# Joined changes in the distances, the key loads and the feed-forward's weights of a gated cross-attention block

### What does this kernel compute?

```python
x = x + tanh(g_xattn[0]) * align(ctx, layernorm(x))
x = x + tanh(g_ffn[0]) * transformer_moe(layernorm(x))
x = x + tanh(g_xattn[1]) * cross(layernorm(x), ctx, ctx, mask)
x = x + tanh(g_ffn[1]) * fp4_ffn(layernorm(x))

def align(a, b):       # pairwise distances, dynamic time warping, path
    D = sqrt(max(|a|^2 + |b|^2 - 2 a.b, 0))             # 1024 x 512
    R[i, j] = D[i, j] + min(R[i-1, j], R[i, j-1], R[i-1, j-1])
    out[j] += a[i]     # for each (i, j) on the path traced back through R
# transformer_moe: causal self-attention (16 heads of 16), then a mixture of
#   experts: top 2 of 8, capacity 512, gelu(h @ W1) @ W2
# cross: 16 heads of 16, softmax of masked q.k * 4, output projection
# fp4_ffn: w_down(silu(w_gate h) * (w_up h)), inner width 704; weights and rows
#   of each product pass through
def fp4_quant_dequant(x):              # blocks of 16 along the last dim
    scale = maximum(max(|xb|) / 6, 1e-12)
    idx = searchsorted(_MID, |xb / scale|)
    return _GRID[idx] * sign(xb) * scale
```

### What was edited?

Three parts are changed together.

*Distances and key tiles.* The k of a cut are grouped so that a bank takes as many tiles as fit in 512 columns (10, 8, 6, 5, 4, 4), 40 groups in all. A group has one closing matmul, which reads the same `rows_j` piece once for each tile. PE's order is now: tiles of groups 0 and 1, row norms, tiles of group 2, three closes, then group by group. DVE and ACT read their tile at its place in the bank; PE waits for the first tile of the group behind the one that left the bank. `KEEP` is 5.

*Key loads.* The loads of steps 1 to 3 move from `load_first` to the start of `load`.

*Feed-forward weights.* A new class `FfnWeights` loads the raw weights in the route's block, quantises them on DVE and ACT (DVE takes the three operations that POOL had), turns them on PE into banks that ACT copies out, and spills them to DRAM (`wgu_d`, `wd_d`), all beside POOL's scatters. SP's last wait there is for the spill. `fp4_ffn` only reads them back: its first block issues four loads and waits for none; the tanh joins the layer norm, and PE waits for the weights behind its first turn.

```diff
-KEEP = 3
+KEEP = 5
...
+        groups, place = [], {}
+        for q, (a, z) in enumerate(cuts):
+            per = 512 // (z - a)
+            for k0 in range(0, RB, per):
+                ks = range(k0, min(k0 + per, RB))
+                for k in ks:
+                    place[q * RB + k] = (len(groups), (k - k0) * (z - a))
+                groups.append((q, ks))
+        first_of = [q * RB + ks[0] for q, ks in groups]
...
+                def tiles(g):
+                    q, ks = groups[g]
+                    a, z = cuts[q]
+                    if g >= 4:
+
+                        n = first_of[g - 3]
+                        if n > RB:
+                            pe.wait_ge(rectified, n - RB)
+                        else:
+                            pe.wait_ge(clipped, n)
+                    for k in ks:
+                        c = place[q * RB + k][1]
+                        for h in range(DH):
+                            for b in range(B):
+                                nc.tensor.matmul(ps[g % 4][32 * b:32 * b + 32, c:c + z - a], ctxT[:, b, h, k:PADI:RB],
+                                                 xnT[:, h, b * S + a:b * S + z], start=(h == 0 and k == ks[0]), stop=False,
+                                                 tile_position=(0, 32 * b), skip_group_check=True)
+
+                def close(g):
+                    q, ks = groups[g]
+                    a, z = cuts[q]
+                    row = rows_j[:, a:z]
+                    nc.tensor.matmul(ps[g % 4][:, 0:len(ks) * (z - a)], share[:, :],
+                                     ap_of(row, 0, [row.ap[0], [0, len(ks)], [1, z - a]]), start=False, stop=True,
+                                     skip_group_check=True).then_inc(prod, 1)
+
+                tiles(0)
+                tiles(1)
                 for b in range(B):
                     pe.wait_ge(squared, b + 1)
...
+                tiles(2)
                 pe.wait_ge(told, 16)
                 pe.wait_ge(jnormed, 1)
-                for n in range(4):
-                    close(n)
-                for n in range(4, len(cuts) * RB):
-                    tiles(n)
-                    close(n)
+                for g in range(3):
+                    close(g)
+                for g in range(3, len(groups)):
+                    tiles(g)
+                    close(g)
...
                      ones[:, 0:NH * self.keys].bitcast(BF16)).then_inc(self.came, 16)
+    def load(self, sp):
+        n2 = self.units
         for p in range(1, NG):
             self.load_step(sp, p)
-
-    def load(self, sp):
-        n2 = self.units
         for p in range(NG, STEPS):
...
+    def solo_scale(self, dve, n):
+
+        self.scale(dve, n)
+        nc, (src, dst, r, w, i) = self.nc, self.at(n)
+        dve.wait_ge(self.inverted, n + 1)
+        nc.vector.tensor_tensor(self.blocks(self.v[0:r, i, 0:w]), self.blocks(src), self.wide(self.inv, r, w, i),
+                                ALU.mult).then_inc(self.divided, 1)
+        dve.wait_ge(self.signed, n + 1)
+        sgn = self.blocks(self.sgn[0:r, i, 0:w])
+        nc.vector.tensor_tensor(sgn, sgn, self.wide(self.amax, r, w, i), ALU.mult).then_inc(self.sscaled, 1)
+
+    def solo_finish(self, dve, n):
+        self.grade(dve, n)
+        nc, (src, dst, r, w, i) = self.nc, self.at(n)
+        dve.wait_ge(self.graded, n + 1)
+        dve.wait_ge(self.sscaled, n + 1)
+        nc.vector.tensor_tensor(dst, self.hi[0:r, i, 0:w], self.sgn[0:r, i, 0:w], ALU.mult).then_inc(self.done, 1)
...
+        srcs = [self.dr[:, 0, :], self.dr[:, 1, :], w2[:, 0:half], w2[:, half:2 * half],
+                self.wr[0:self.last, FPAD - 1, :, :].rearrange("p i k -> p (i k)")]
+        self.q = Quantizer(nc, nm, [(x, x) for x in srcs], half, 1)
...
+    def store(self, sp):
+        sp.wait_ge(self.kept, FPAD)
+        sp.dma_start(self.wd_d[:, 0:FPAD - 1, :], self.wd[:, 0:FPAD - 1, :]).then_inc(self.stored, 16)
+        sp.dma_start(self.wd_d[0:self.last, FPAD - 1, :], self.wd[0:self.last, FPAD - 1, :]).then_inc(self.stored, 16)
+        sp.wait_ge(self.kept, len(self.banks))
+        sp.dma_start(self.wgu_d, self.wgu[:, :, :, :]).then_inc(self.stored, 16)
+        sp.wait_ge(self.stored, 48)
+
+    def vector(self, dve):
+        q = self.q
+        dve.wait_ge(self.got, 80)
+        for n in range(len(q.jobs)):
+            q.solo_scale(dve, n)
+            if n:
+                q.solo_finish(dve, n - 1)
+        q.solo_finish(dve, len(q.jobs) - 1)
...
+    def tensor(self, pe):
+        for n, (jobs, r, wide, parts, dst) in enumerate(self.banks):
+            pe.wait_ge(self.q.done, jobs)
+            if n >= 2:
+                pe.wait_ge(self.kept, n - 1)
+            for src, c, k, m in parts:
+                last = self.nc.tensor.transpose(self.ps[n % 2][0:k, c:c + m], src,
+                                                self.ident[0:m, 0:m])
+            last.then_inc(self.turned, 1)
...
+                sp.dma_start(gate[:], ap_of(d["g_ffn"], 0, [[0, P], [1, 2]])).then_inc(gated, 16)
+                sp.dma_start(wgu[:, :, :, :], wgu_d).then_inc(came, 16)
+                sp.dma_start(wd[:, 0:FPAD - 1, :], wd_d[:, 0:FPAD - 1, :]).then_inc(came, 16)
+                sp.dma_start(wd[0:last, FPAD - 1, :], wd_d[0:last, FPAD - 1, :]).then_inc(came, 16)
...
+            layer_norm(nc, e1, x_sb, xn, "ff", tanh)
...
             turn_x(0)
+            pe.wait_ge(came, 48)
```

More of the change, by code:

```diff
@@ L343, in _ @@
             def _(pe):
-                def tiles(n):
-                    (a, z), k = cuts[n // RB], n % RB
-                    if n >= 4 + RB:
-                        pe.wait_ge(rectified, n - 3 - RB)
-                    elif n >= 4:
-                        pe.wait_ge(clipped, n - 3)
-                    for h in range(DH):
-                        for b in range(B):
-                            nc.tensor.matmul(ps[n % 4][32 * b:32 * b + 32, 0:z - a], ctxT[:, b, h, k:PADI:RB],
-                                             xnT[:, h, b * S + a:b * S + z], start=(h == 0), stop=False,
-                                             tile_position=(0, 32 * b))
-                def close(n):
-                    a, z = cuts[n // RB]
-                    nc.tensor.matmul(ps[n % 4][:, 0:z - a], share[:, :], rows_j[:, a:z], start=False,
-                                     stop=True).then_inc(prod, 1)
-                for n in range(4):
-                    tiles(n)
+                def tiles(g):
[23 more added lines that the diff above has]
+                tiles(1)
                 for b in range(B):
@@ L396, in _ @@
                 for k in range(RB):
-                    dve.wait_ge(prod, k + 1)
-                    nc.vector.tensor_scalar(stage[0][:, 0:WIDTHS[0], k], ps[k % 4][:, 0:WIDTHS[0]], norms[:, k:k + 1], 0.0, ALU.add,
+                    g, c = place[k]
+                    dve.wait_ge(prod, g + 1)
+                    nc.vector.tensor_scalar(stage[0][:, 0:WIDTHS[0], k], ps[g % 4][:, c:c + WIDTHS[0]], norms[:, k:k + 1], 0.0, ALU.add,
                                             ALU.max).then_inc(clipped, 1)
@@ L496, in rectify @@
                                 act.wait_ge(stored[j], 16)
-                    nc.scalar.activation(stage[q % 2][:, 0:z - a, k], ps[n % 4][:, 0:z - a], ACT.Relu,
+                    nc.scalar.activation(stage[q % 2][:, 0:z - a, k], ps[g % 4][:, c:c + z - a], ACT.Relu,
                                          bias=norms[:, k:k + 1]).then_inc(rectified, 1)
@@ L1476, with route @@
 FULL = 1 << 16
-def route(nc, d, h2T, hn, xs, slots, gates, sent):
+def route(nc, d, h2T, hn, xs, slots, gates, sent, ffn):
     with ExitStack() as es1:
@@ L1524, in _ @@
                                  zeros[:, :, :]).then_inc(cleared, 16)
+                ffn.load(sp)
+                ffn.store(sp)
             @block.gpsimd
@@ L1552, in _ @@
                                  stop=True).then_inc(counted, 1)
+                ffn.tensor(pe)
             @block.scalar
@@ L1846, in moe @@
                              scale=vecs[:, 0, :], bias=vecs[:, 1, :])
[L1847 removed]
+            route(nc, d, h2T, hn, xs, slots, gates, sent, FfnWeights(nc, es1, d, wgu_d, wd_d, ident))
         experts(nc, d, y_sb, ident, vecs, xs, ys, slots, gates, came)
```

163 lines of the change are left out of this document (60 added, 103 removed).

### Where does the old version spend its time?

One profiled execution on the slowest core, in us unless ns is written; L12 is line 12 of the kernel. 1 busy time (PEld: TensorE's weight loads), 2 busy tenths in 40 slices (PEclk: granted clock), 3 DMA queues, 4 the chain that ended last, 5 costly groups with the idle time before them and its releaser, 6 DMA issues. The chain is left out here.

```text
span 2556.8 us, 37341 instructions
## 1 busy us (share of the span) xinstructions
PE 1810.9 (71%) x12012; PEld 1047.7 (41%) x12076; DVE 1589.8 (62%) x6659; ACT 961.8 (38%) x1796; POOL 264.1 (10%) x239
## 2 busy tenths in 40 slices
PE   6999830394727888852596950699999999814875
PEld 3776520142625555442264640334343343313553
DVE  4479999898657888731010112767767777266984
ACT  1355432352004666620110200256666666512331
POOL 2000000000000000004000022000000000034652
PEclk8555555697868999975798985699999999956997
DMA  3011110234010000002505016222222220010000
GB/s 118 28 59 55 60 59 26 65 130 154 2 63 9 2 10 10 2 17 102 177 17 181 25 47 138 55 55 42 35 62 42 42 42 1 1 34 1 1 0 33
DMA packets 92069, 127.89 MB, mean 50 GB/s; under 512 B 11624, under 2 KB 69410, under 8 KB 90750
## 3 DMA queue, kind: packets, MB, share of 16 engines
q1 hardware_dynamic: 74196, 95.99, 13.6%
q10 hardware_dynamic: 14640, 22.28, 2.5%
q0 software_dynamic: 3072, 7.53, 1.0%
HBM read 85.41 MB, written 41.24 MB: 50 GB/s over the span
## 5 line engine op out<-in xcount | busy, mean ns | idle before, releaser
L1195 DVE CUSTOM_DVE_ANT_0 xam_junk<-xam_s,xa_mask_q 128x512 bf16<-128x512 f32 x512 | 339.6, 690 | 151.0 <-PE xam_s L1100 150.0
L1268 ACT ACTIVATE xam_exp<-xam_s 128x512 f32<-128x512 f32 x512 | 301.4, 598 | 184.9 <-PE xam_s L1134 129.6
L1100 PE MATMUL xam_s<-xa_kT,xa_qT 96*128 96x512 bf16 x512 | 201.5, 396 | 16.5 <-DVE xam_max L1195 13.1
L1131 PE MATMUL xam_s<-xa_qT,xa_kT 99*128 99x512 bf16 x512 | 196.7, 384 | 9.1 <-ACT xam_exp L1268 8.9
L1134 PE MATMUL xam_s<-xa_mask_k,identb 128*128 128x512 bf16 x452 | 172.2, 381 | 0.0
L353 PE MATMUL ps_d<-xnT,ctxT 128*32 128x112 f32 (+4 forms) x3168 | 158.0, 348 | 10.0 <-ACT stage L497 8.8
L430 DVE TENSOR_TENSOR_SCAN cost<-m,cost,dist_chunk 128x33 f32<-128x33 f32 x576 | 164.2, 285 | 0.2 <-issue 0.2
L1195 DVE CUSTOM_DVE_ANT_0 l0m_junk<-l0m_s,l_tri_q 128x128 bf16<-128x128 f32 (+3 forms) x256 | 118.7, 488 | 43.0 <-PE l0m_s L1100 40.3
L359 PE MATMUL ps_d<-rows_j,share 4*128 4x112 f32 (+4 forms) x396 | 140.6, 456 | 0.8 <-ACT rows_j L469 0.8
L1717 PE MATMUL ex_up<-ex_xT,ex_w 128*128 128x512 f32 x256 | 121.3, 634 | 25.6 <-DVE ex_xT L1749 13.4
L1147 PE MATMUL xam_o<-xam_exp,xa_vt 128*32 128x512 f32 x1024 | 137.2, 605 | 0.0
(11 more groups left out here) (329 smaller groups left out, 3601.7 us busy)
## 6 DMA issues: line engine op xcount, KB each, us to landing
xa_kT<-keys_d SPq DMA_DIRECT2D x96, 128.0 KB, 4.6
dist_chunk<-dist SPq DMA_DIRECT2D x36, 264.0 KB
values_d<-kv_values SPq DMA_DIRECT2D x16, 512.0 KB, 2.7
ex_w<-L_ffn_W ACTq DMA_DIRECT2D x8, 1024.0 KB, 18.8
ex_w<-L_ffn_W SPq DMA_DIRECT2D x8, 1024.0 KB, 16.2
xa_mask<-mask_BxSxS_ik SPq DMA_DIRECT2D x4, 2048.0 KB, 11.6
xa_vt<-values_d SPq DMA_DIRECT2D x16, 512.0 KB, 6.6
keys_d<-kv_keys SPq DMA_DIRECT2D x16, 384.0 KB, 2.5
```

Source lines behind the costliest of these rows:

```text
L1100: nc.tensor.matmul(ps1[n % 2][:, 0:w], qT[0:STK, slot(g, h), qt * P:(qt + 1) * P], kT[0:STK, slot(g, h), f * 512:f * 512 + w], start=True, ...
L1131: nc.tensor.matmul(o[:, q0:512], kT[:, slot(g, h), kt * P:(kt + 1) * P], qT[:, slot(g, h), q0:512], start=True, stop=False)
L1195: nc.vector.tensor_tensor_reduce(junk[:, n % NJ, 0:w], ps1[n % 2][:, 0:w], heads.bias_q(g, qt, f), 1.0, NEG * 4, ALU.add, ALU.max, mx[:, g ...
L1268: nc.scalar.activation(ebuf[at % NE][:, q0:512], ps2[at % 2][:, q0:512], ACT.Exp).then_inc(exped, 1)
```

### How fast was the old version?

| | us |
|---|---|
| median of 3 runs | 2556.68 |
| lowest, highest | 2555.08, 2559.41 |
| profiled execution: its own time | 2558.81 |
| its span, first to last instruction | 2556.8 |
| mean granted clock of TensorE in the span | 0.801 of full speed |

### Faster or slower?

Run time went down by 4.7%.

The changed kernel takes 2435.07 us (median of 4 runs, 2431.78 to 2436.49) against 2555.88 for the kernel before: a ratio of 0.9527, 95% interval 0.9515 to 0.954, or 121 us less. The forecast was 2449 in a range of 2432 to 2476: the direction and most of the terms held, and the gain was 11 us larger than forecast. One run of the kernel before that the first experiments are set against took 2831.31 us at a mean granted clock of 0.663; it is left out of every ratio.

A forecast was written before the change was run, and what follows sets the result against it. VectorE and TensorE were each busy for most of the span, neither full: a chain of stages with different limits. Terms of -30.6 (distances), -7 (key buffers), -20.1 (key loads) and -52 (feed-forward weights) sum to -110: 2449 us, range 2432 to 2476.

The forecast's parts named there:

- Part B: Cross-attention: moving the key loads of steps 1 to 3 into the attention block gives -20.1 us (-10 to -22).
- what C takes away: Feed-forward: no wait for weights before the norm, -7.4 us, and no quantiser or turns, -52.7; together -60.1.
- the five buffers: Backtrack: five key buffers in place of three end ACT's waits for key stores, -7 us (0 to -8.2).
- The first store: Distances: joined closes let DVE's first clips end at 84.6 us in place of 96.66, a gain of 12.1 (3 to 16.3).
- The stall behind it: DTW loop: of 23.0 us of stalls behind the first, about 4.5 stay, near chunk 3.
- The route's +8: Route: quantising, turning and spilling the feed-forward weights there delays the next block by 8 us (+4 to +28).
- Rival 2: Distances: PE keeps the full clock in the denser stream, gain there 39 us, total 2440; chance 15%.
- rival 1: Route: DVE and Pool hold each other up, DVE ends 20 us late, total 2469; chance 15%.
- Rivals 3, 4 and 5: PE low, key stores not limiting, 2465, 12%; moved loads late, 2469, 5%; cross-attention clock falls, slower, 2560 and more, 2%.

### Why was the prediction right, and where a size was off?

**Part B, what C takes away, and the five buffers went as worked out.** The 20 us of issues left the path and nothing waited for them elsewhere: 10.0 us from load to norm with that part alone. The issues even take 11 us in their new place (1553.46 to 1564.6) and not 20. In the feed-forward -7.8 and -52.7 stand against -7.4 and -52.7. For the buffers the bound taken was DVE's wait of 8.22 us, and the runs give 5 to 8.

**The first store was mis-sized: -19.8 in place of -12.1.** The step was "I take the first 20 k at full clock, the norms at 8.6 and the rest at the lower level". Three of its prices were too high: norms and 30 k of tiles took 15.7 us from PE's start (53.92 to 69.57), not 19.7, as the clock stayed at its upper level up to 70; the first close cost 1.2 and not 1.7; and the clips took 5.92 and not 7.4, because 0.225 us a clip was read from the earlier trace rows at a group of four, while 33 in a run take 0.18 each. That is 6 us. PE also started 1.9 us earlier (55.82 in the earlier trace rows), and the profiled execution of before was itself late at this mark: three kernels with the old distances start the loop at 101.7 to 103.1, not 104.9.

**The stall behind it was forecast at 4.5 us and is 0.** The second store was to leave at 117 and left at 100.66. Here the step was the price of a close as 1.06 - 0.49 = 0.57 us and of the 64-wide k by it: joining was to save only passes. The runs show that 0.57 was not the price of a close. In a run a close costs 0.37 us at the lower clock (11.12 us for 30) and the tiles 0.45 (64 wide); alternating, the two cost 1.21 together, 0.3 of it for going from one kind to the other and back. Joined closes end that cost, too, and by doing so give PE the slack in which it then stands idle. **Rival 2, the full clock, is what the windows show** up to 100, but for the dip between 70 and 80; but as a cause it is half right: in the kernel with closes in runs 36 us of the 42 still come by the median, and 30 in its profiled execution, whose windows have the lower level from 75 to 100. The range's lower end was set by that rival at 2432, and the result lies just inside it; by the prediction's own terms (2440 less 5) it would be 2435, which is where the result stands, and the upper end 2474, not 2476.

**The route's +8 was met by luck, and rival 1 was half right.** The step was "the store of 1.44 MB costs 4.9" with 3.3 us behind it: the spill was to end the block. DVE's passes did end within a microsecond of the sum (39.5 us in place of 40, in which two errors cancel: the tensor_scalar passes took 3.1 us, not 5.2, and the five two-input passes 27.2, not 26), and the spill left when it was to. But the block ended on POOL. The term put at nothing was POOL's side of rival 1: DVE kept its length (1.49 us for 1280, 1.47 by the earlier trace rows), while POOL's scatters took 6.5 us more, and the last of them landed 2.4 us late beside the spill. Of the 6.7 us "between the last scatter and the next block" 2.3 are that landing and 4.4 POOL's end of the block, not 3.3; behind the spill it is 1.6, as the kernel without the wide tensor_scalar shows. With POOL as fast as before, the spill would have ended the route at about 1181.3 in place of 1184.25, 3 us sooner (an estimate from 1179.65 and that 1.6): so rival 1 did cost time, and the size came out right because that cost made up for a block's end that was priced too high.

The Trainium skill, "SBUF — State Buffer", section "Who interferes with whom", infers that a two-input tensor_tensor does not starve descriptor generation. Here scatters beside such passes grew, to a median of 1.11 us with and without the wide tensor_scalar; but a scatter also takes its slots from SBUF (`moe_slots` in its row), and no run tells that reading from the writing of descriptors, so the inference is neither confirmed nor refuted. That a tensor_scalar in two-port mode can shut POOL out, as the same section says, agrees with the scatters of up to 2.11 us that stay beside one-input passes, though no run has such a pass alone.

**Rivals 3, 4 and 5 fell.** The key stores were the limit, nothing waited for the moved loads, and the attention kept its clock, 0.99 over 565 us in both kernels, and its length: 531.9 us from the first maximum to the last.

**Open:** what makes the granted clock fall. Between 65 and 80 it fell in the kernel before, the changed one, and those with single closes; with three tiles to a bank it held until past 90. In the changed kernel it came back within 10 us, in the alternating one not before 280, with PE never idle. No run separates the run of closes from the load in front of it.

### What carries over to other kernels?

Price an instruction that alternates with another kind on the same engine from a run of its own, not from the difference of two periods: part of the period is the change of kind, and an edit that puts like beside like gets that back as well (0.3 of 1.21 us a k here, more than the fewer passes gave). A wait at the end of a block for transfers that nobody needs yet, and work on constants, belong beside the nearest stretch where the engines idle; what their removal gives could be priced to a microsecond from the marks at the block's ends, what the quantising costs in its new place could not. When two engines share a stretch for the first time, ask for both which one would pay, and whether it ends last: a sum that comes out right does not show that its last term was the one that ended the stretch.

### What did the runs show of the hardware?

- Alternating the eight matmuls of a tile (128x32 weights) with one close (4x128 weights) costs 0.3 us a k at the lower granted clock over the same instructions in runs (1.21 against 0.90 us, 64 columns).
- An indirect transfer issued by POOL takes 0.97 us alone. Of the 25 that start while DVE quantises the median takes 1.22 us and the longest 1.94; of 19 beside one-input passes alone 0.99 and 2.11. DVE's two-input passes keep their 1.49 us per 1280 elements beside them.
- A scatter issued 0.5 us behind a transfer of 1408 KB from SBUF to DRAM lands 4.7 us after its start (in the changed kernel and in the one with the weights alone), and 2.3 us where none is just ahead of it.
- The same 21 key transfers took SP 20 us to issue at the start of the cross-attention, straight behind the first loads there, and 11 us in the attention's block; what makes the difference was not tried.
